# Layer one's routed experts on the rows sent to them only

## The diff under test

The routed experts no longer run on every token. For all 16 tiles of 128 tokens, layer one's normalised rows, values and router outputs are now made during the first sequence's slots. A VectorE chain with one group of counting matmuls gives every (token, choice) a place in a table of rows in DRAM, sorted by expert, each expert's rows padded to tiles of 128. GpSimd scales each row by its score and writes it there by 32 indirect transfers. There are 40 routed tiles (4096 rows and up to 8 padded tiles) and 16 tiles of the shared expert, 56 parts in all: the shared ones begin in slots 17, 19, ... 47 and the routed ones in slots 49 to 88, one a slot. A routed tile is loaded, transposed and split; TensorE reads its expert's number into a register, which addresses the weights. Each part's result is stored to DRAM, and from slot 96 on GpSimd gathers the two routed results of each token by 32 more indirect transfers, and VectorE adds them to the shared part. The DRAM table is cleared in layer zero. All loops of layer one are unrolled, and the splitting of the experts' weights moves into the first sequence's slots.

```diff
+SHARED = TILES
+ROUTED = 2 * TOK // P + EXPERTS
+PARTS = SHARED + ROUTED
+FIRST_ROUTED = 3 * SLOTS + 1
+def begins(k):
+    if k < SHARED:
+        return SLOTS + 2 * k + 1
+    return FIRST_ROUTED + k - SHARED
+def combines(q):
+    return 6 * SLOTS + 4 * q
...
+        def load_rows(j):
+            if j == 0:
+                sp.wait_ge(wv_split, 1)
+                sp.wait_ge(wqkv_split, 1)
+                for r in range(4):
+                    sp.wait_ge(rows_out[r], 16 * (2 * TILES // 4))
+            wait(sp, x_turned, j - 2)
+            sp.dma_start(gx[:, j % 3], rows_d[P * j:P * j + P]).then_inc(gx_in[j % 3], 16)
+        def store_part(k):
+            sp.wait_ge(ys_done, k + 1)
+            sp.dma_start(parts_d[tile_rows(k)], ys[:, k % 3]).then_inc(y_out[k % 3], 16)
...
+        def send_rows(u):
+            c, t, r = u % 2, u // 2, u % 4
...
+            wait(pool, rows_out[r], 16 * (u // 4))
+            pool.tensor_scalar(xs[:, r], x[:, t], mv[:, t, 0:1], scale[:, c, t:t + 1], ALU.subtract, ALU.mult)\
+                .then_inc(scaled, 1)
+            pool.wait_ge(scaled, u + 1)
+            pool.indirect_dma_start(rows_d, bass.IndirectOffsetOnAxis(ap=at_i[:, c, t:t + 1], axis=0),
+                                    xs[:, r], None).then_inc(rows_out[r], 16)
+        def fetch_parts(q):
+            if q == 0:
+                wait_parts_stored(pool)
+            wait(pool, gy_done, q - 1)
+            for c in range(2):
+                for m in range(BT):
+                    pool.indirect_dma_start(yg[:, q % 2, c, m], None, parts_d,
+                                            bass.IndirectOffsetOnAxis(ap=at_i[:, c, 2 * q + m:2 * q + m + 1], axis=0))\
+                        .then_inc(yg_in[q % 2], 16)
...
+        for b in range(3, 6):
+            spread_values(b)
+            spread_sums(b, 0)
+            spread_sums(b, 1)
+        spread_values(6)
+        fetch_parts(0)
+        fetch_parts(1)
...
-        def up(b, u, i):
-            t, g = unit(u)
...
-            for c in range(CH):
-                s = slice(t * P, (t + 1) * P)
-                last = three(bank[7 - i][:, 0:GE], xh[:, c, s], xl[:, c, s],
-                             w13_hi[:, g, c, i, :], w13_lo[:, g, c, i, :], c == 0, c == CH - 1)
...
-            for e in range(EX):
-                last = three(bank[6][:, t * HID:(t + 1) * HID], hT_hi[:, t, e, :], hT_lo[:, t, e, :],
-                             w2_hi[:, e, :], w2_lo[:, e, :], e == 0, e == EX - 1)
...
+        def up(k):
+            wait(pe, h_done, k)
+            j = k - SHARED
...
+            if j < 0:
+                e = slice(EX - 1, EX)
+            else:
+                pe.wait_ge(gx_low, j + 1)
+                e = bass.ds(pe.value_load(owner_i[0:1, j:j + 1], min_val=0, max_val=EXPERTS - 1), 1)
+            for c in range(CH):
+                if j < 0:
+                    hi, lo = xh[:, c, k * P:(k + 1) * P], xl[:, c, k * P:(k + 1) * P]
                 else:
+                    hi, lo = gxh[:, j % 2, c, :], gxl[:, j % 2, c, :]
+                last = three(bank[7][:, 0:UP], hi, lo, w13_hi[:, e, c, :].rearrange("p e n -> p (e n)"),
+                             w13_lo[:, e, c, :].rearrange("p e n -> p (e n)"), c == 0, c == CH - 1)
+            last.then_inc(up_done, 1)
+            return e
...
+        def down(k, e):
+            pe.wait_ge(h_low, k + 1)
+            wait(pe, ys_done, k)
+            wait(pe, gx_low, turned_rows(k))
+            three(bank[6][:, 0:HID], hT_hi[:, k % 2], hT_lo[:, k % 2],
+                  w2_hi[:, e, :].rearrange("p e n -> p (e n)"), w2_lo[:, e, :].rearrange("p e n -> p (e n)"),
+                  True, True).then_inc(y_done, 1)
```

More of the change, by code:

```diff
@@ L1045, in layer_one @@
     wo = sb("w_out1", [P, CH, HID], F32)
[L1047 to L1053, removed]
+    flat = wqkv[:].rearrange("p c n -> p (c n)")
+    gx = flat[:, 0:3 * HID].rearrange("p (r n) -> p r n", r=3)
+    th, tu, hh = (flat[:, 3 * HID + i * 2 * P:3 * HID + (i + 1) * 2 * P].rearrange("p (r n) -> p r n", r=2)
+                  for i in range(3))
+    ms = sb("ms", [P, TILES], F32)
+    rms = sb("rms", [P, TILES], F32)
+    half = sb("half1", [P, TILES], F32)
     bq = sb("bq", [P, CH], F32)
@@ L1096, in layer_one @@
[L1096 to L1107, removed]
@@ L1108, in layer_one, with place, by_tile @@
-    xo = sb("xo", [P, BT, HID], F32)
+    gxh = sb("gxh", [P, 2, CH, P], F32R)
+    gxl = sb("gxl", [P, 2, CH, P], F32R)
+    hT_hi = sb("hT_hi", [P, 2, P], F32R)
+    hT_lo = sb("hT_lo", [P, 2, P], F32R)
+    g32 = g16[:].rearrange("p t n -> p (t n)").bitcast(F32)
+    en = sb("en", [P, TILES, EXPERTS], F32)
+    TE = TILES * EXPERTS
+    def place(i, n=1):
+        return g32[:, i * TE:(i + n) * TE]
+    def by_tile(part):
+        return part.rearrange("p (t e) -> p t e", e=EXPERTS)
+    en1, score, ranked, top = (by_tile(place(i)) for i in range(4))
@@ new lines, in layer_one @@
+    chosen = sb("chosen", [P, TILES + 1, EXPERTS], BF16)
+    count_i = sb("count_i", [P, EXPERTS], I32)
+    tiles_i = sb("tiles_i", [P, EXPERTS], I32)
+    tilesf = sb("tilesf", [P, EXPERTS], F32)
+    begin = sb("begin", [P, EXPERTS], F32)
+    end = sb("end", [P, EXPERTS], F32)
+    at = sb("at", [P, 2, TILES], F32)
+    at_i = sb("at_i", [P, 2, TILES], I32)
+    share = sb("share", [P, 2, TILES], F32)
+    scale = sb("scale", [P, 2, TILES], F32)
+    owner = sb("owner", [P, ROUTED], F32)
+    owner_i = sb("owner_i", [P, ROUTED], I32)
@@ L1110, in layer_one @@
     w_in = sem("w1_in")
-    w13_in = [sem(f"w13_in{g}") for g in range(EX // EG)]
-    w2_in = sem("w2_in")
+    raw_in = [sem(f"raw_in{i}") for i in range(2)]
+    wo_in = sem("wo1_in")
     consts = sem("consts1")
@@ L1152, in layer_one @@
     s1_done = sem("s1_done")
-    w3_done = sem("w3_done")
-    w1_done = sem("w1_done")
+    scaled = sem("scaled")
+    rows_out = [sem(f"rows_out{i}") for i in range(4)]
+    gx_in = [sem(f"gx_in{i}") for i in range(3)]
+    x_turned = sem("x_turned")
+    gx_high = sem("gx_high")
+    gx_low = sem("gx_low")
+    up_done = sem("up_done")
     tanh_done = sem("tanh_done")
@@ L1167, in layer_one, with stage_views, tile_rows, ysum @@
     xo_done = sem("xo_done")
-    stored = sem("stored")
+    stored = [sem(f"stored{i}") for i in range(2)]
     block = ctx.enter_context(nc.Block())
[L1170 to L1187, removed]
+    STAGED = ("w13", 2), ("w2", 3, 9), ("w13", 0), ("w13", 1), ("w2", 0, 3)
+    LINKS = 24
+    def stage_views(i, hi, lo):
+        what = STAGED[i]
+        if what[0] == "w13":
+            src = raw[:, i % 2].rearrange("p (m e n) -> p e m n", m=2 * CH, e=EG)
+            e = slice(EG * what[1], EG * what[1] + EG)
+            return src, tuple(w[:, e].rearrange("p e c (i n) -> p e (c i) n", i=2) for w in (w13_hi, w13_lo))
+        e = slice(what[1], what[2])
+        src = raw[:, i % 2, 0:(what[2] - what[1]) * HID].rearrange("p (e n) -> p e n", n=HID)
+        return src, (w2_hi[:, e], w2_lo[:, e])
+    def tile_rows(k):
+        at_row = P * (k - SHARED if k >= SHARED else ROUTED + k)
+        return slice(at_row, at_row + P)
+    def ysum(q):
+        return yg[:, q % 2, 0]
+    def wait_parts_stored(eng):
+        for r in range(3):
+            eng.wait_ge(y_out[r], 16 * len(range(r, PARTS, 3)))
     @block.sync
     def _(sp):
-        def store(b):
-            sp.wait_ge(xo_done, b + 1)
-            sp.dma_start(out_d.rearrange("(b t p) d -> b p t d", b=BATCHES, p=P)[b], xo[:]).then_inc(stored, 16)
         sp.dma_start(bq[:], bq_d).then_inc(w_in, 16)
@@ new lines, in _ @@
+        for slot in range(FIRST_ROUTED + ROUTED + 4):
+            for k in parts_at(slot - 2):
+                store_part(k)
+            for k in parts_at(slot + 3):
+                if k >= SHARED:
+                    load_rows(k - SHARED)
+        for q in range(BATCHES):
+            load_shared(q)
+            if q >= 2:
+                store(q - 2)
+        store(BATCHES - 2)
+        store(BATCHES - 1)
+        for i in range(2):
+            sp.wait_ge(stored[i], 16 * BATCHES // 2)
@@ new lines, in _ @@
+        constants()
+        roots()
+        pool.memset(chosen[:], 0.0)
+        pool.memset(vm[:], 0.0).then_inc(tabled, 1)
+        add_branch(1)
+        power(1)
+        split_values()
+        tables()
+        pool.wait_ge(tabled, 3)
+        spread_values(0)
+        for b in range(2, BATCHES):
+            add_branch(b)
+            power(b)
+            if b - 2 < len(STAGED):
+                split_staged(b - 2)
+        spread_sums(0, 0)
+        spread_sums(0, 1)
+        spread_values(1)
@@ L1304, in _ @@
-        program(pool, prologue, body, add)
+        spread_values(6)
+        fetch_parts(0)
+        fetch_parts(1)
+        for q in range(BATCHES - 1):
+            add(q)
+            if q + 2 < BATCHES:
+                fetch_parts(q + 2)
+            if q == 2:
+                spread_sums(6, 0)
+            if q == 3:
+                spread_sums(6, 1)
```

(137 more changed lines are left out.)

751 lines of the change are left out of this document (414 added, 337 removed).

## The computation

```python
xn = _layernorm(x, axis=-1)
s = _L1_attn_ref(xn, ...)                       # 16 heads of 16, causal softmax
# experts, on the 2048 rows xf of xn
scores = jax.nn.sigmoid(xf @ gate_w.T)
_, sel = jax.lax.top_k(scores + expert_bias[None, :], 2)
rin = xf[tok_idx] * sc_sorted[:, None]          # a row times its score, sorted by expert
for e in range(8):                              # w1, w3: 128 x 256, w2: 256 x 128
    h = silu(rin @ w1[e].T) * (rin @ w3[e].T)
    out_sorted += (sorted_exp == e) * (h @ w2[e].T)
routed = zeros.at[tok_idx].add(out_sorted)
shared = (silu(xf @ sw1.T) * (xf @ sw3.T)) @ sw2.T
x = x + s * silu(routed + shared)
```

## The kernel as it stood

| what | us |
|---|---|
| median of 3 runs (1128.63 to 1130.67) | 1130.66 |
| the profiled execution | 1124.41 |
| its span in the trace | 1122.7 |
| TensorE matmul busy | 1060.9 (94%) |
| TensorE weight load busy | 904.5 (81%) |
| VectorE busy | 722.4 (64%) |
| ScalarE busy | 582.6 (52%) |
| GpSimd busy | 315.1 (28%) |

### Profiler output for the unedited kernel

One profiled execution on the slowest core, in us unless ns is written; L12 is line 12 of the kernel. 1 busy time (PEld: TensorE's weight loads), 2 busy tenths in 40 slices (PEclk: granted clock), 3 DMA queues, 4 the chain that ended last, 5 costly groups with the idle time before them and its releaser, 6 DMA issues. The chain is left out here.

```text
span 1122.7 us, 24623 instructions
## 1 busy us (share of the span) xinstructions
PE 1060.9 (94%) x8480; PEld 904.5 (81%) x8480; DVE 722.4 (64%) x2013; ACT 582.6 (52%) x1427; POOL 315.1 (28%) x321
## 2 busy tenths in 40 slices
PE   5999999999999999999999996899999899999996
PEld 4888888888888888888888885777878787877875
DVE  6866655656656656657556565676676767676663
ACT  7545545445545545455455443655554646455552
POOL 6323324324324323333334224421111101111000
PEclk9999999999999999999999998899999999999999
DMA  6001001001001001001000002100000000000000
GB/s 208 2 1 46 4 1 47 0 0 47 0 0 47 0 0 47 0 0 47 0 0 1 1 1 90 56 1 11 1 9 0 9 0 9 0 9 9 0 11 10
DMA packets 10444, 20.46 MB, mean 18 GB/s; under 512 B 1312, under 2 KB 7328, under 8 KB 10400
## 3 DMA queue, kind: packets, MB, share of 16 engines
q1 hardware_dynamic: 10400, 19.88, 5.1%
HBM read 17.78 MB, written 2.10 MB: 18 GB/s over the span
## 5 line engine op out<-in xcount | busy, mean ns | idle before, releaser
L446 POOL TENSOR_TENSOR gated_lo<-gated,gated_hi 128x512 fp32r<-128x512 f32 x64 | 83.0, 1297 | 359.2 <-ACT gated_hi L550 359.2
L824 PE MATMUL bank<-xn_hi,w_hi 128*128 128x512 f32 x380 | 156.0, 410 | 0.9 <-ACT q L505 0.9
L824 PE MATMUL bank<-xn_lo,w_hi 128*128 128x512 f32 x380 | 149.2, 393 | 0.0
L824 PE MATMUL bank<-xn_hi,w_lo 128*128 128x512 f32 x380 | 148.4, 390 | 0.0
L631 DVE SCALAR_TENSOR_TENSOR gated<-th,bank 128x512 f32<-128x512 f32 x64 | 44.0, 687 | 129.3 <-ACT sq L555 124.9
L1591 ACT ACTIVATE prob<-bank,nmax 128x256 f32<-128x256 f32 x128 | 60.6, 473 | 109.5 <-DVE nmax L1395 109.1
L640 DVE TENSOR_TENSOR acc<-bank,acc 128x512 f32<-128x512 f32 x128 | 88.3, 690 | 44.6 <-PE bank L950 44.5
L611 DVE TENSOR_TENSOR aw<-bank,decay 128x256 f32<-128x256 f32 x256 | 105.9, 414 | 0.0
L913 PE MATMUL bank<-aw,v 128*64 128x256 f32 (+1 forms) x1024 | 98.6, 335 | 0.0
L618 DVE TENSOR_TENSOR q_lo<-q,q_hi 128x512 fp32r<-128x512 f32 x64 | 52.1, 814 | 65.1 <-ACT q_hi L509 65.1
L1682 PE MATMUL bank<-w_hi,xh 128*128 128x384 f32 x192 | 74.2, 386 | 19.7 <-DVE hT_lo L1434 19.5
(11 more groups left out here) (223 smaller groups left out, 3031.3 us busy)
## 6 DMA issues: line engine op xcount, KB each, us to landing
w_stage<-in_w SPq DMA_DIRECT2D x16, 640.5 KB, 4.8
w<-in_w SPq DMA_DIRECT2D x3, 768.0 KB, 6.2
x<-in_x SPq DMA_DIRECT2D x4, 512.0 KB, 6.1
out<-xo SPq DMA_DIRECT2D x8, 256.0 KB, 2.1
w<-in_w SPq DMA_DIRECT2D x1, 1152.0 KB, 10.0
wqkv<-in_wqkv SPq DMA_DIRECT2D x1, 776.0 KB, 9.9
w_out<-in_wo SPq DMA_DIRECT2D x1, 256.0 KB, 9.7
w_sc<-in_ffn_sc SPq DMA_DIRECT2D x1, 128.0 KB, 8.6
```

Of the source, the lines that this page charges most:

```text
L446: pool.tensor_tensor(gated_lo[:, s % 2, :], gated[:], gated_hi[:, s % 2, :].bitcast(F32), ALU.subtract).then_inc(gated_split, 1)
L824: last = pe.matmul(out, a[:, i, c, cols], b[:, c, toks], start=(c == 0 and a is w_hi and b is xn_hi), stop=(c == CH - 1 and a is w_lo))
```

## Expected

TensorE was taken to bound layer one. Slot terms 53 + 85 + 152 + 82 + 5 = 377 us against 410 gave 33 us less, a few more from a lighter start: 1093 us, between 1042 and 1155.

## Measured

New time over old: 1.0712, so slower.

The kernel became slower: 1208.93 us (median of 4 runs, 1207.28 to 1214.28) against 1129.64 us for the kernel before on the same chip, a ratio of 1.0712 with a 95% interval of 1.069 to 1.0733. The profiled execution took 1209.58 us, with a span of 1207.6 us.

The account below looks back on a forecast made before the run.

Parts of the forecast that it names:

- about 85 us of matmuls spared: Layer one, TensorE: expert matmuls and transposes were put at 156 us before and about 70 us after, some 85 us less.
- some 37 us: Whole kernel: 377 us of slots against 410 makes 33 us less, and a few more from a lighter start.
- slots 0 to 16 were put at 53 us: Slots 0 to 15, where VectorE and GpSimd prepare all sequences: 3.3 us a slot as before, 53 us in the sum.
- slots 16 to 48 at 85: Slots 16 to 47, a shared part in every second slot: 2.35 us a slot plus 10 us of routing, 85 us.
- slots 48 to 88 at 149: Slots 48 to 88, a routed part each: 3.35 us a slot plus 15 us of waiting, 152 us in its own sum.
- slots 88 to 127 at 88: Slots 89 to 127: a drop to about 2.1 us a slot, 82 us in its own sum, the first gather's 5 us apart.
- 3.35 us: Each routed slot, 48 to 88: TensorE needs about 2.6 us, VectorE about 3.0 from reductions and copies, so 3.35 us.
- 15 us for the rows: Routed slots, 48 to 88: 15 us of waiting for the scattered rows, on top of the slots' own time.
- 5 for the first gather: Late slots of layer one: the first gather of routed results costs 5 us, a separate term of the sum.
- The way to slower that was named: Routed slots: scatters, register load and longer chain stop TensorE, its clock falls; 5 us a slot, about 1160 us; slower 0.31.
- The lighter start: Start of the kernel: expected to save a few us beyond the 33 us from the slots.
- VectorE's 0.28 us: Routed slots: lower end of VectorE's reductions and copies, 0.28 to 0.42 us each, behind its 3.0 us a slot.

## Review

### Why the prediction was wrong

It forecast 1093 us; the kernel takes 1209, 79 us more than before. The step that failed, and the main cause, is its premise: that TensorE's work alone sets the time of layer one's slots (one head each), so that about 85 us of matmuls spared would bring some 37 us. The saving hardly came, and what the change added then counted nearly in full. Taking by estimate 95 us of expert matmuls from the kernel before, and adding nothing, brought 8 us (1122.1 against 1130.0; single runs 1111 to 1126). In slots 48 to 88 of that run, at a granted clock of 0.96, TensorE stood idle 24.3 us of 122.5, where it had been 8.3 of 130.0: waits on ScalarE's copy of the turned probabilities (9.3 us) and on the experts' hidden rows on VectorE (10.6 us) took the place of the matmuls. The 94% of TensorE's busy time was no proof: a matmul's record lasts 0.28 us where the next starts 0.11 us later, so the busy share can hide short waits.

By stretch, the terms of the prediction's sum, grouped as in the trace, against what it measured: slots 0 to 16 were put at 53 us and took 59.8; slots 16 to 48 at 85 and took 115.8; slots 48 to 88 at 149 and took 165.8; slots 88 to 127 at 88 and took 129.8. So about 72 of the 116 us by which the forecast missed lie in the second and the last, where little or no expert work was left and the slots were to fall to 2.35 and 2.1 us.

Where the 79 us come from, by taking parts of the changed kernel out one after the other, in this order:

- Without the 40 routed tiles it takes 1168.7 us: the tiles cost 40 us. They are packed one in each slot, so that TensorE has no less to do there than before (busy 104.0 us in slots 56 to 88, where it was 95.6), and the bank that a tile's rows and the last tile's result share adds a round trip: 4.0 us a slot against 3.2 before. The prediction had 3.35 us, from TensorE at 2.6 us and VectorE at 3.0. TensorE was busy 3.25 us a slot, VectorE 2.6, and TensorE stood idle 0.73 us a slot: in 32 slots 12.0 us for the bank, and 9.6 us where the expert's number is read into its register. So this step failed twice: TensorE's term was too small, and the trip between the engines was left out.
- Without the scatters and gathers as well it takes 1139.5 us: they cost 29 us. The prediction had 15 us for the rows and 5 for the first gather. A scaling and a scatter are 2.6 us of GpSimd, 1.22 us of it the scaling alone; the attention's own small operations queue behind them, for which TensorE stood 8.5 us, and 7.6 us more for the first tile.
- What remains, with one expert of nine, is 10 us slower than the kernel before with all nine. With the clock held up by idle matmuls, and with three banks of PSUM for the scores where the change leaves two, it is 1103.9 us. So a lower clock and two score banks together took 36 us there: TensorE's saving did shorten the slots once its clock was held, to 2.50 us each from 48 to 88. But that is 26 us below the kernel before without any of the routed work, which had cost 69 us.

The prediction overlooked in the diff that the scores lost one of three banks of PSUM to the turned hidden rows. In the kernel before that alone costs 75 us (1204.8 us), almost the measured loss, but it isn't the cause of it: with the bank given back and the hidden rows turned elsewhere the changed kernel took 1200.7 us, 8 us less. In slots 56 to 88 of the changed kernel TensorE's scores wait for no exponential; they come behind the waits of the routed tile. That theory was mine and it fell.

Slots 88 to 127, forecast at 2.1 us, took 3.3. The clock was still full (1.00) in slots 88 to 96, which took 2.9 us each. Between 1080 and 1084.3 us TensorE was busy 2.21 of 4.30 us; then the clock fell, and from 1090 to 1187 us the granted clock was 0.64 of 2.4 GHz, that is, the lower level of 1.2 GHz most of the time. Idle matmuls from slot 90 on held it at 0.96 in slots 96 to 127 and made the kernel 16 us faster (1192.4). The way to slower that was named, idleness and a falling clock at 1160 us, was right in kind and put in the wrong place: the routed slots kept a clock of 0.97, and the emptier ones on both sides lost it (0.85 in slots 16 to 48). The Trainium skill, page "TensorE: Matmul & The Clock Gate", section "What's actually happening", has two levels of the clock and none between; the trace agrees, with matmuls of 256 columns 0.12 us apart in the routed slots and 0.22 us apart at 796 us, in a stretch where the granted clock was 0.75 on average.

Slots 0 to 16, forecast at 3.3 us, took 3.7: all sequences are prepared there in turns of VectorE and GpSimd (adds of 1.27 us, weight splits of 2.2 to 4.6 us in one go), as forecast, with a clock of 0.86. VectorE's centring of 128 rows took up to 1.17 us beside a weight split and 0.39 us without, which the prediction had no term for. The lighter start didn't come: slot 0 began 9 us later than before (715.8 against 706.5 us).

The size of the spared work was not taken from a run of its own: it stands as estimated from the distance of matmuls. VectorE's 0.28 us stands in none of the rows that the prediction names for it; the maximum over 128 columns does take 0.28 us in that trace. What holds the start and slots 0 to 48, 38 us longer than before in the trace, was tested for the scatters (10 us) and for the third bank (1 us) alone. How the 36 us split between clock and banks without the routed tiles stays open, and how much of slots 96 to 127 is the sums on VectorE and how much the gathers.

### What to carry to other kernels

Before work is taken off the engine that looks full, leave out some of it with nothing put in its place and time that: if 95 us of matmuls bring 8, a cleverer way to save them has little to set against a scatter, a gather and one more bank. Packed one tile to a slot, with its input and output in one bank, moved work made a slot longer than the full list that it replaced (4.0 us against 3.2); spreading it over slots that have a hole for it was not tried here, and would be the next thing to try. And look at TensorE's granted clock wherever it is spared: here it fell to 0.64 where the experts' work was gone, and part of the saving went into slower matmuls of the rest.

### What the runs showed of the hardware that was not expected

Idle matmuls paid: 16 of 256 columns for each pair of slots made the kernel 16 us faster, since the granted clock stayed at 0.96 in place of 0.65.

A GpSimd scaling of 128x256 values with two scalars takes 1.22 us where VectorE's of the same form (the centred rows of the kernel before) takes 0.41, and is longer than the 1.06 us that the scatter itself keeps GpSimd busy. A scatter of 128 rows of 1 KB landed 2.5 us after its issue, a gather 2.7 us. The Trainium skill, page "DMA: Bandwidth & Descriptors", section "Anatomy of one DMA — SWDGE (gpsimd) path", gives about 2.0 us and the bytes at 436 GB/s, which makes 2.3 us by estimate for 128 KB; the trace has 0.2 and 0.4 us more.

The same VectorE operation, a centring of 128x256 values, took 0.39 us with no weight split on GpSimd beside it (at 764.5 us) and 0.6 to 1.17 us beside one. No run leaves one of the two out, so that the split is the cause is not shown.

Reading the expert's number into TensorE's register and addressing the weights by it cost 0.28 us a tile: 32 routed slots took 118.3 us with a constant in its place and 127.4 with the register.

Two score banks in place of three cost 75 us in the kernel before; in the changed kernel the third bank, given back with one more wait on another bank, brought 8.
